# Graph attention on TensorE: source rows from weight-stationary products, a bias added by matmul, and small steps in another order

**Profiler page.** The page is one execution under the profiler, slowest core; times in us unless marked ns, Lnnn a source line. Parts: engine busy times, 40 slices in busy tenths (PEclk is TensorE's granted clock), DMA queues, the critical chain, the costliest instruction groups (busy, mean ns, idle before and its releaser), DMA issues.

```text
span 452.0 us, 5761 instructions
## 1 busy us (share of the span) xinstructions
PE 386.3 (85%) x1514; PEld 214.9 (48%) x1515; DVE 297.8 (66%) x658; ACT 206.6 (46%) x513; POOL 227.3 (50%) x251
## 2 busy tenths in 40 slices
PE   6949956988797499789999994999999999998990
PEld 3516423877643234245555542554444444437690
DVE  3788998789999896545664533544555944545655
ACT  2677993625999104654444431344434334103231
POOL 8245750020000233657777777777777777748000
PEclk9968999969999969969999996999999999999995
DMA  7471320000000003657777777777777677750002
GB/s 172 95 262 34 78 60 18 1 0 3 0 0 1 0 1 92 200 162 207 211 210 210 211 208 210 213 207 215 210 206 212 198 208 210 210 142 0 2 1 60
DMA packets 22221, 55.87 MB, mean 124 GB/s; under 512 B 4086, under 2 KB 9274, under 8 KB 22188
## 3 DMA queue, kind: packets, MB, share of 16 engines
q0 software_dynamic: 15184, 47.54, 36.9%
q1 hardware_dynamic: 5674, 6.69, 5.2%
q10 hardware_dynamic: 1330, 1.23, 1.0%
HBM read 53.05 MB, written 2.39 MB: 123 GB/s over the span
## 4 chain that ended last, share of the span: by engine, by line
PE 39%; DVE 26%; POOL 17%; issue 7%; DMA 5%; ACT 4%; POOLq 0%; DVEq 0%; ACTq 0%
PE ps L1332 37%; POOL arena L480 15%; DVE arena L903 7%; DVE x L1075 3%; DMA arena<-q_table,t_odd 3%; DVE q_sb L1094 2%; DVE q_sb L1101 2%; DMA arena<-hot_table,t_even 2%; DVE adj L1094 1%; DVE adj L1101 1%; DVE arena L898 1%; POOL x L480 1%; PE ps L1350 1%; DVE arena L1200 1%; ACT xT L526 1%
## 5 line engine op out<-in xcount | busy, mean ns | idle before, releaser
L1200 DVE TENSOR_TENSOR arena<-arena,ps 128x1024 f32<-128x1024 f32 x83 | 101.2, 1221 | 103.5 <-DMA arena<-q_table,t_odd 82.0
L1332 PE MATMUL ps<-arena,hot 128*128 128x512 f32 x332 | 163.2, 615 | 1.0 <-DVE arena L1200 1.0
L480 POOL DMA_INDIRECT arena<-q_table,t_even x83 | 79.0, 952 | 36.9 <-issue 22.2
L480 POOL DMA_INDIRECT arena<-q_table,t_odd x83 | 79.6, 959 | 25.3 <-issue 25.3
L1332 PE MATMUL ps<-parts,hotT 125*128 x166 | 77.0, 546 | 9.0 <-DVE arena L1200 8.0
L1332 PEld LDWEIGHTS ps<-arena,hot 128*128 128x128 f32 x332 | 58.0, 194 | 51.1 <-issue 44.0
L712 ACT ACTIVATE hot<-h_sb,ones 128x128 fp32r<-128x128 f32 x83 | 33.3, 401 | 106.4 <-PE ps L1332 106.4
L1332 PEld LDWEIGHTS ps<-parts,hotT 125*128 125x128 f32 x166 | 30.5, 197 | 58.0 <-issue 57.7
L1332 PE MATMUL ps<-arena 128*128 128x376 f16 (+1 forms) x178 | 33.1, 333 | 14.3 <-DVE arena L903 7.6
L903 DVE TENSOR_SCALAR arena<-iota,t_column,t_weight 128x376 f16<-128x376 f16 x140 | 42.5, 375 | 0.0
L445 POOL DMA_INDIRECT arena<-hot_table,t_even x28 | 28.0, 999 | 24.2 <-PE ps L1332 13.1
(11 more groups left out here) (252 smaller groups left out, 546.9 us busy)
## 6 DMA issues: line engine op xcount, KB each, us to landing
arena<-q_table,t_even POOLq DMA_INDIRECT x83, 3.7
arena<-q_table,t_odd POOLq DMA_INDIRECT x83, 3.7
q_table<-q_sb SPq DMA_DIRECT2D x5, 224.0 KB
w_sb<-in_L_gnn_W SPq DMA_DIRECT2D x1, 1024.0 KB, 11.6
x<-in_x ACTq DMA_DIRECT2D x1, 560.0 KB
out<-x SPq DMA_DIRECT2D x5, 112.0 KB
w_sb<-in_L_gnn_W SPq DMA_DIRECT2D x1, 512.0 KB, 12.1
arena<-hot_table,t_even POOLq DMA_INDIRECT x28, 2.7
```

The costliest lines, as they stand in the source:

```text
L480: pool.indirect_dma_start(to, None, q_dram[:, :], bass.IndirectOffsetOnAxis(ap=index, axis=0)).then_inc(done, 16)
L1200: V.tensor_tensor(both, both, ps[:, 5 + i % 2, :].unsqueeze(1).to_broadcast([128, 2, HID]), ALU.max).then_inc(maxed, 1)
L1332: return nc.tensor.matmul(o, a, b, start=start, stop=stop, skip_group_check=True)
```

**Timings so far.**

- median of three runs: 457.03 us
- profiled execution: own time / span: 453.81 / 452.0 us
- mean granted TensorE clock: 0.945 of full
- busy: TensorE / VectorE / ScalarE / GpSimd: 386.3 / 297.8 / 206.6 / 227.3 us
- granted clock 92 to 94 / 94 to 96 / 96 to 98 / 98 to 100 / 100 to 102 us: 1.00 / 0.69 / 0.50 / 0.50 / 0.60
- counts' last product / first maximum / first join / last weighting ends: 76.6 / 101.18 / 118.52 / 149.5 us
- VectorE begins to write the normalised x2 / TensorE begins to turn it: 167.32 / 169.28 us

**Reference program.**

```python
def gat_layer(x, src, dst, W, att_src, att_dst, bias):
    h = (x @ W).reshape(n, H, F)
    a_src = jnp.sum(h * att_src[None], axis=-1)
    a_dst = jnp.sum(h * att_dst[None], axis=-1)
    e = jax.nn.leaky_relu(a_src[src] + a_dst[dst], 0.2)
    m = jax.ops.segment_max(e, dst, num_segments=n)
    ex = jnp.exp(e - m[dst])
    denom = jax.ops.segment_sum(ex, dst, num_segments=n)
    alpha = ex / (denom[dst] + 1e-16)
    msg = h[src] * alpha[..., None]
    return jax.ops.segment_sum(msg, dst, num_segments=n).reshape(n, H * F) + bias
...
x = _layernorm(x + _L0_gnn_ref(x, edge_index, ...), axis=-1)      # mean over neighbours, two linear maps
x = _layernorm(x + _L1_gnn_ref(x, edge_index, ...), axis=-1)      # gat_layer, residual, norm, relu
x = _layernorm(x + _L2_gnn_ref(x, ..., edge_index, 16), axis=-1)  # an MLP on every edge
x = _layernorm(x + _L3_gnn_ref(x, edge_index, ...), axis=-1)
```

**Change tried.**

1. The sources' terms of all 4 heads are now made as a [4, 625] result with the attention columns of the weights stationary (4 products, 512 and 113 columns wide), copied by ScalarE to `sources`, and spread to all partitions with a one-hot column of the identity, K = 4, 2 products a row. The ten narrow products that give both ends' terms per node come after the first two spread rows.
2. The bias is added to h by a fifth product per tile (a row of ones by the bias row), K = 1; GpSimd's addition of x1 and bias is gone, and VectorE adds x1.
3. ScalarE splits the counts two tiles ahead of the copies of the turned tiles, not one.
4. VectorE scales the sources' terms after the first head's maxima, and adds the own edges to the diagonal blocks after all the maxima.
5. Products of zeros: 5 new ones before the turns of the counts, 12 instead of 14 behind the aggregation, 3 instead of 4 per tile before the turns of x2.

```diff
--- before.py
+++ after.py
@@ -198,6 +198,7 @@
         a2 = a1 + H * N
         dst_row = arena[:, a2:a2 + H * N].rearrange("p (h s) -> p h s", h=H)
         a3 = a2 + H * N
+        sources = arena[0:H, a3:a3 + N]
         top = sb("top", [128, NT, H], f32)
         down_flat = sb("down_flat", [128, NT, H], f32)
         down = sb("down", [128, NT, H], f32)
...
@@ -455,11 +457,7 @@
                         use, j = divmod(g - 1, GROUPS)
                         gather_hots(g, j, use)
                 pool.wait_ge(agg_done, NT)
-                nc.gpsimd.memset(h_ones[:, :, :, F:F + 1], 1.0)
-                pool.wait_ge(x_ready, NT)
-                pool.wait_ge(rows_loaded, 80)
-                nc.gpsimd.tensor_tensor(x1_bias[0:NP, :, :], x1[0:NP, :, :], rows[0:NP, 1, :].unsqueeze(1).to_broadcast([NP, NT, D]),
-                                        ALU.add).then_inc(bias_added, 1)
+                nc.gpsimd.memset(h_ones[:, :, :, F:F + 1], 1.0).then_inc(den_ones, 1)
 
                 if fast:
                     pool.wait_ge(firsts_known, 1)
@@ -610,8 +608,9 @@
                     if fast:
                         if d == 0:
                             split_counts(0)
-                        if d + 1 < NT:
-                            split_counts(d + 1)
+                            split_counts(1)
+                        if d + 2 < NT:
+                            split_counts(d + 2)
                     to = (adjT_r if fast else adjT).rearrange("p (s d) -> p s d", s=NT)[0:NP, :, d * NP:(d + 1) * NP]
                     act.wait_ge(adjT_done, 2 * d + 1)
                     copy(to[:, 0:NT - 1, :], ps[0:NP, turn_bank(d), 0:FULL].rearrange("p (s d) -> p s d", d=NP))
@@ -622,20 +621,25 @@
 
 
                 copy_xT(1)
-                act.wait_ge(ends_of_h, 1)
-                copy(h_sb[0:NP, :, D:WX],
-                     ps[0:NP, 7, 0:2 * H * NT].rearrange("p (b a) -> p b a", b=NT)).then_inc(ends_copied, 1)
+                act.wait_ge(sources_done, 1)
+                copy(sources, flat[0:H, row_bank(2):row_bank(2) + N]).then_inc(sources_copied, 1)
 
                 def copy_row(r):
 
                     act.wait_ge(row_done, r + 1 if r < H else r + 2 - (r - H) % 2)
-                    row = (src_row[0:NP, r, :] if r < H else
-                           (src_row, dst_row)[(r - H) % 2][0:NP, (r - H) // 2, :])
                     at = row_bank(r)
+                    if r < H:
+                        copy(src_row[0:NP, r, :], flat[0:NP, at:at + N]).then_inc(row_copied, 1)
+                        return
+                    row = (src_row, dst_row)[(r - H) % 2][0:NP, (r - H) // 2, :]
                     copy(row.rearrange("p (b s) -> p b s", b=NT),
                          flat[0:NP, at:at + NT * 128].rearrange("p (b s) -> p b s", b=NT)[:, :, 0:NP]).then_inc(row_copied, 1)
 
                 for r in range(H):
+                    if r == 2:
+                        act.wait_ge(ends_of_h, 1)
+                        copy(h_sb[0:NP, :, D:WX],
+                             ps[0:NP, 7, 0:2 * H * NT].rearrange("p (b a) -> p b a", b=NT)).then_inc(ends_copied, 1)
                     copy_row(r)
 
                 def exp_above(i):
@@ -1058,12 +1062,13 @@
                     settle()
                     V.tensor_copy(first_at[0:NP, :], begin[0:NP, :]).then_inc(firsts_known, 1)
 
-                for b in range(NT):
-                    at = (b * NT + b) * NP
-                    own = adjT_r[0:NP, at:at + NP] if fast else adjT[0:NP, at:at + NP]
-                    step(V.tensor_tensor(own, own.bitcast(f32), ident[0:NP, 0:NP], ALU.add))
-                dve.wait_ge(ends_copied, 1)
-                V.tensor_scalar(src02[0:NP, :, :], h_sb[0:NP, :, D:D + H], 0.2, None, ALU.mult).then_inc(src_scaled, 1)
+                def own_edges():
+
+                    for b in range(NT):
+                        at = (b * NT + b) * NP
+                        own = adjT_r[0:NP, at:at + NP] if fast else adjT[0:NP, at:at + NP]
+                        step(V.tensor_tensor(own, own.bitcast(f32), ident[0:NP, 0:NP], ALU.add))
+
                 last_steps = []
 
                 def best(h, b):
@@ -1114,14 +1119,19 @@
                                     rden[0:NP, :, h].unsqueeze(2).to_broadcast([NP, NT, F]), ALU.mult).then_inc(sum_read, 1)
                     dve.wait_ge(sum_read, h + 1)
 
-                    step(V.tensor_tensor(tmp[0:NP, :, head], tmp[0:NP, :, head], x1_bias[0:NP, :, head], ALU.add))
-
-                dve.wait_ge(bias_added, 1)
+                    step(V.tensor_tensor(tmp[0:NP, :, head], tmp[0:NP, :, head], x1[0:NP, :, head], ALU.add))
+
+                dve.wait_ge(rows_loaded, 80)
                 settle()
                 for h in range(H):
                     for b in range(NT):
                         best(h, b)
+                    if h == 0:
+                        dve.wait_ge(ends_copied, 1)
+                        V.tensor_scalar(src02[0:NP, :, :], h_sb[0:NP, :, D:D + H], 0.2, None, ALU.mult).then_inc(src_scaled, 1)
                     down_of(h)
+                own_edges()
+                settle()
                 join(0)
                 for i in range(HEADS):
                     if i + 1 < HEADS:
@@ -1520,13 +1530,14 @@
                 if fast:
                     pe.wait_ge(lin_high, NT)
                     pe.wait_ge(lin_low, NT)
+                    keep_busy(5, 7)
                 for d in range(NT):
                     turn_adj(d)
                     if d >= 1:
                         aggregate(d - 1)
                 aggregate(NT - 1)
 
-                keep_busy(14, 7)
+                keep_busy(12, 7)
                 if fast:
                     pe.wait_ge(deg_ready, 1)
                     mm(ps[0:NP, 6, 0:NT], upto[0:NP, 0:NP], deg[0:NP, :], True, False)
@@ -1535,19 +1546,26 @@
                 pe.wait_ge(folded, 2)
                 turned(1)
 
-                for b in range(NT):
+                for lo, hi in ((0, 512), (512, N)):
                     for c in range(DC):
-                        last = mm(ps[0:NP, 7, 2 * H * b:2 * H * (b + 1)], xT[:, c, b * NP:(b + 1) * NP], g1[:, c, D:WX],
-                                  c == 0, c == DC - 1)
-                last.then_inc(ends_of_h, 1)
+                        last = mm(flat[0:H, row_bank(2) + lo:row_bank(2) + hi], g1[:, c, D:D + H], xT[:, c, lo:hi], c == 0, c == DC - 1)
+                last.then_inc(sources_done, 1)
+
+                def ends():
+
+                    for b in range(NT):
+                        for c in range(DC):
+                            last = mm(ps[0:NP, 7, 2 * H * b:2 * H * (b + 1)], xT[:, c, b * NP:(b + 1) * NP], g1[:, c, D:WX],
+                                      c == 0, c == DC - 1)
+                    last.then_inc(ends_of_h, 1)
 
                 def products(b):
 
                     if b == 2:
                         pe.wait_ge(row_copied, H + 2)
                     for c in range(DC):
-                        last = mm(ps[0:NP, 3 + b, 0:D], xT[:, c, b * NP:(b + 1) * NP], g1[:, c, 0:D], c == 0, c == DC - 1)
-                    last.then_inc(h_done, 1)
+                        mm(ps[0:NP, 3 + b, 0:D], xT[:, c, b * NP:(b + 1) * NP], g1[:, c, 0:D], c == 0, False)
+                    mm(ps[0:NP, 3 + b, 0:D], ones[0:1, 0:NP], rows[0:1, 1, :], False, True).then_inc(h_done, 1)
 
 
                 def spread_row(r, columns):
@@ -1558,11 +1576,24 @@
                                   ident[0:NP, 0:NP], True, True)
                     last.then_inc(row_done, 1)
 
+                def spread_sources(r):
+
+                    for lo, hi in ((0, 512), (512, N)):
+                        last = mm(flat[0:NP, row_bank(r) + lo:row_bank(r) + hi], ident[0:H, r:r + 1].to_broadcast([H, NP]),
+                                  sources[:, lo:hi], True, True)
+                    last.then_inc(row_done, 1)
+
+                pe.wait_ge(sources_copied, 1)
+                for r in range(2):
+                    spread_sources(r)
+                ends()
+                spread_sources(2)
                 pe.wait_ge(ends_copied, 1)
                 if fast:
                     pe.wait_ge(ends_read, 1)
-                for r in range(H):
-                    spread_row(r, h_sb[:, :, D + r:D + r + 1])
+                spread_sources(3)
+                pe.wait_ge(rows_loaded, 80)
+
                 def spread_down(h):
                     pe.wait_ge(down_ready, 2 * h + 2)
                     pe.wait_ge(row_copied, H + 2 * h)
@@ -1586,6 +1617,7 @@
                         for b in range(NT):
                             products(b)
                         pe.wait_ge(h_copied, NT)
+                        pe.wait_ge(den_ones, 1)
                 for i in range(HEADS):
                     h, s = i // NT, i % NT
                     if s == 0 and h >= 2:
@@ -1604,7 +1636,7 @@
                 keep_busy(8, 6)
                 for b in range(NT):
```

(5 more changed lines are left out.)

**Forecast.** TensorE was taken to set the pace before the first maximum, then h and the gapless exponentials. Attention 0 and filler 1.2 us faster took 457.0 to 455.8, put at 455.5 because the profiled time lay below the median; range 452.0 to 458.3.

**Effect.** Change in run time: +1.3%.

The change makes the kernel slower: 462.64 us against 456.09 us (medians of 10 runs each), a ratio of 1.0132 with a 95% interval of 1.0097 to 1.0167. The profiled execution took 458.5 us (span 456.7 us against 452.0 before) and is among the quickest of the changed kernel, whose own times go from 458.7 us at a mean granted clock of 0.948 to 463.9 us at 0.938.

A forecast was written before the change was run, and what follows sets the result against it.

The forecast's parts named there:

- The path: First attention layer: TensorE's restart waits for all of h, then ScalarE's exponentials run without a gap; attention 0, give or take 1 us.
- the sooner start of the maxima: VectorE's first maximum in the first attention layer: 3.2 us early, 1.9 left after added VectorE work, doubted to get through.
- the price of the bias product: TensorE's products for h: one 256-column bias product of 0.43 us on each of five tiles, 4.48 us becoming 6.6.
- 2.0 us won before: First down rows, before h: starting at about 103.7 us instead of 105.66, spent on the 2.1 us of bias.
- The sum: Whole kernel: attention 0 and about 1.2 us from fewer fillers before x2's turns, so 1.2 us faster, 457.0 to 455.8.
- the strongest way to the other side: TensorE's clock halves during the new gap and moved narrow products; h 3 us later, kernel 458.5 us; no separate chance given.
- The rival: Clock at half over the new gap and moved narrow products before h: 3 us later, 458.5 us; no separate chance given.
- A reading of the trace before: Before the first maximum: ten 8-column products on TensorE took 3.58 us, nearly all weight load.
- The new order: Wide source products first, narrow ones between the spreads: first down rows at about 103.7 us instead of 105.66.
- The earlier split of the counts: Before the first maximum: takes some 0.9 us off, moving it from about 98.9 to 98.0 us.
- The shorter filler before x2's turns: Before the turns of x2: five fewer of 22 filler products, some at half clock, give about 1.2 us.

**Why the prediction was wrong.**

The kernel was forecast at 455.5 us within 452.0 to 458.3, 0.3% below the 457.03 us then known, and came out 1.3% slower than before: 462.64 us against 456.09, the medians of ten runs.

**The main cause, and what was missed.** Two losses, both on TensorE between the turns (transposes) of x1, the first layer's result, and the end of h. (1) The new products for the sources have 4 output rows, and the spreads of their result to all partitions read 4 rows of the array. With them TensorE's clock fell to 1.2 GHz and stayed there for 10 to 17 us in four profiled executions of four kernels, where the kernel before lost it for 6.8. With the same products over 128 rows, in number and columns the same, the clock never fell in this stage in two profiled executions, and the time went from 1.0132 to 1.0029 of before, about 4.7 us; with the bias on GpSimd in both it went from 1.0084 to 0.995. (2) The bias product on each tile of h costs 0.8 us instead of 0.43. Added alone to the kernel before it cost 0.9% (457.17 us, 1.0048 to 1.0134), which is 4.1 us; taken away from the 128-row version it gave 0.8% (1.0029 to 0.995). Taken away from the changed kernel it gave 0.5%, with wide intervals (1.0097 to 1.0167 and 1.0047 to 1.0122). The three parts close the account: 1.0% for the clock, 0.8% for the bias, and a gain of 0.5% for the rest of the change make the 1.3%.

**The path was read rightly.** The prediction said that the sooner start of the maxima would not reach the end, since TensorE's restart waits until all of h is finished and copied, and the exponentials that it feeds had no slack. So it was: the first maximum came at 96.98 us instead of 101.18, VectorE then waited 3.31 and 2.28 us for the exponentials, and the stretch from the restart behind h to the normalised x2 was 54.4 us in both kernels. That is also why what was added before the end of h went into the total.

**The step that failed first: the price of the bias product.** It was put at 0.43 us, the time of a 256-column float32 product in a row of like products; 2.1 us for five tiles, just balancing 2.0 us won before. Measured, a tile went from 0.90 to 1.68 us and h from 4.5 to 8.4, 3.9 us: 1.8 more than forecast. The second half of the price is not columns. The bias product reads one row, its neighbours 128, and at each of the two changes the next weight load came 0.33 us after the one before it had ended and started together with its product, instead of ahead of it under the product before. With the bias product made over 128 rows a tile took 1.29 us, the price of the prediction.

**The step that failed second, and the larger one: the clock.** The sum priced every new product at full clock (0.86 and 0.2 us for the wide ones) and put the loss of it at nothing; it stood only as the strongest way to the other side, for 3 us and 458.5 us. It cost 4.6 us before the restart behind h, the difference between the changed kernel and its 128-row version (28.8 and 24.2 us after the first turn of x1). The rival named the fall but put it down to the new gap and to the narrow products. The trace after shows TensorE busy for all of 96 to 104 us while the clock went from 1.00 to 0.71 and 0.50. More filler did not help: eleven 512-column products of zeros put into the gap and between the narrow products left the time at 1.0157 of before (1.0055 to 1.0258), and the clock fell at 98.1 us. What helped was rows, with the gap and the narrow products left in place. In the changed kernel the half clock made the second pair of source rows take 4.59 us instead of 2.39, and the first down rows 4.1 instead of 2.3. A reading of the trace before went wrong with it: the 3.58 us of the ten narrow products were put down to weight load alone, but the clock was at half from 94.8 us, and at full clock the same ten took 2.26 us.

The Trainium skill, TensorE: Matmul & The Clock Gate, section "What's actually happening", says that the gate is set "based on how busy the PE has been recently". This trace agrees only if busy is not the busy time of the profile: TensorE was busy throughout, over 4 rows, at half clock, and over 128 rows it kept the full clock.

**What held.** The new order, priced at full clock, was to begin the first down rows 2.0 us sooner; with whole-array products and the bias on GpSimd they began 13.1 us instead of 14.0 us after the turns of x1, which themselves came 0.9 us sooner after the counts: 1.8. The earlier split of the counts was priced at 0.9 us, and the stretch that it shortens became 0.9 shorter. With both losses taken out the kernel ran at 0.995 of before (0.9924 to 0.9976). The shorter filler before x2's turns was priced at 1.2 us; between the two profiled executions it was 1.5 (0.47 us from the first written x2 to the first turn, for 1.96), but that size is partly luck. That wait was 0.92 us in an execution with the old filler and the bias product added, and 0.46 to 1.24 us in the six with the new one.

**What stays open.** The 128-row version changed the products that make the sources (4 output rows) and the spreads (4 input rows) together. The clock fell during the first spreads (96.0 and 96.4 us) or behind them (98.1 and 98.8 us), and during the second it did not return, which points to the spreads, but no run separates the two. Few rows are not the only way to lose the clock: the kernel before has no such products and lost it at 94.8 us, 0.9 us into its narrow products, which in the 128-row version, between wide ones, kept it. How long the clock is down differs between executions (10.2 us in one of the changed kernel, 17.1 in one with the bias on GpSimd), so the 4.7 us is a mean and not a constant.

**What to carry to other kernels.**

A product is priced by its columns only among products with the same number of rows: in front of and behind a one-row bias product the weight load was uncovered here. A bias added on a path with no slack was cheaper over full rows (0.4 us a tile instead of 0.8), and cheapest on an idle engine. Before replacing full-height products by ones with few rows in the middle of a stage, ask what the clock will do over them, not only whether TensorE is busy; the same work over 128 rows cost nothing more in columns here and kept the clock. And when an engine off the path gets faster, find the wait behind it that sets the pace and price every microsecond that the change adds there.

**What the runs showed of the hardware that was not expected.**

- Products over 4 rows did not keep or bring back TensorE's full clock in any of four profiled executions: four of them (512 and 113 columns) took 4.59 us at 1.2 GHz with TensorE busy throughout, and the same four over 128 rows 2.39 us at 2.4 GHz.
- A change between 128 rows and one row left TensorE's weight loader idle for 0.33 us, twice per tile at full clock: 1.68 us a tile for one row against 1.29 us for 128.
- VectorE's five additions of 125 columns into the adjacency matrix took 3.05 us in the three kernels whose GpSimd adds x1 and bias meanwhile, and 1.07 or 1.08 us in the five without it. Neither was on the path that set the end.
